# Slot tables of an expert layer: row numbers multiplied in by ACT in pieces, partition numbers by DVE

**Trace summary.** How to read it: one execution, slowest core, us unless ns; L and a number is a source line. 1 busy time by engine, 2 the same in 40 slices (tenths; PEclk the granted TensorE clock), 3 DMA queues, 4 the chain that set the end, 5 groups by cost and what they waited for, 6 DMA issues and landing times.

```text
span 844.8 us, 17815 instructions
## 1 busy us (share of the span) xinstructions
PE 704.0 (83%) x5146; PEld 336.8 (40%) x5147; DVE 546.5 (65%) x1195; ACT 530.1 (63%) x701; POOL 488.0 (58%) x382
## 2 busy tenths in 40 slices
PE   5687998999999999999999985824699998999600
PEld 2321222222222222222222213713598888888600
DVE  5686876788878878888788506879234333443276
ACT  5523887888889888898888776712333433343315
POOL 4473564465575655756657707016677777777662
PEclk9756999999999999999999997855799999999955
DMA  5444664332323323233232212400111211113254
GB/s 200 155 165 151 188 202 120 89 76 75 78 70 85 79 75 80 66 86 82 72 79 73 52 33 87 125 7 0 41 52 51 53 50 53 50 53 50 44 174 125
DMA packets 56181, 72.70 MB, mean 86 GB/s; under 512 B 14004, under 2 KB 37044, under 8 KB 55764
## 3 DMA queue, kind: packets, MB, share of 16 engines
q1 hardware_dynamic: 50228, 60.48, 25.2%
q0 software_dynamic: 5056, 10.36, 4.8%
q10 hardware_dynamic: 864, 1.45, 0.5%
HBM read 36.77 MB, written 18.45 MB: 65 GB/s over the span
## 4 chain that ended last, share of the span: by engine, by line
PE 68%; DVE 11%; DMA 7%; SPq 5%; ACT 4%; POOL 3%; issue 3%; ACTq 0%; DVEq 0%; POOLq 0%
PE bank L503 14%; PE bank L494 14%; PE bank L486 13%; PE bank L640 12%; PE bank L653 7%; DMA arena<-m_parts 2%; DVE wgate L1262 2%; PE bank L429 2%; DVE arena L1191 2%; SPq L267 1%; SPq L288 1%; DMA v_all<-first_norm,arena 1%; SPq L269 1%; ACT arena L787 1%; PE bank L625 1%
## 5 line engine op out<-in xcount | busy, mean ns | idle before, releaser
L1019 DVE TENSOR_REDUCE neg_max<-bank 128x1 f32<-128x512 f32 x512 | 330.0, 686 | 86.5 <-PE bank L421 85.4
L757 ACT ACTIVATE arena<-bank 128x1024 f32<-128x1024 f32 x256 | 260.7, 1023 | 68.3 <-PE bank L494 56.2
L421 PE MATMUL bank<-arena 48*128 48x512 bf16 x512 | 168.6, 401 | 3.8 <-DVE neg_max L1019 3.1
L868 POOL TENSOR_TENSOR l_buf<-e_buf,l_buf 128x1024 f32<-128x1024 f32 x32 | 75.3, 2354 | 154.3 <-ACT e_buf L715 154.3
L503 PE MATMUL bank<-arena 50*128 50x512 bf16 x512 | 155.4, 384 | 0.0
L494 PE MATMUL bank<-mask,fold 128*64 128x512 f16 x1024 | 137.9, 388 | 8.8 <-DMA arena<-m_parts 8.0
L486 PE MATMUL bank<-arena,v_cur 128*9 128x512 f32 x1024 | 133.9, 595 | 0.1
L1231 DVE SCALAR_TENSOR_TENSOR mask<-bank,mask 128x512 f32<-128x512 f32 x78 | 53.9, 691 | 113.6 <-ACT mask L820 113.6
L640 PE MATMUL bank<-e_buf,arena 128*128 128x256 f16 x936 | 117.0, 276 | 9.8 <-DVE mask L1231 6.1
L640 PEld LDWEIGHTS bank<-e_buf,arena 128*128 x936 | 91.2, 99 | 24.1 <-issue 13.2
L820 ACT ACTIVATE mask<-bank 128x512 f32<-128x512 f32 x78 | 46.6, 597 | 86.0 <-PE bank L640 86.0
(11 more groups left out here) (178 smaller groups left out, 717.5 us busy)
## 6 DMA issues: line engine op xcount, KB each, us to landing
mask<-arena SPq DMA_DIRECT2D x128, 128.0 KB, 2.3
arena<-qk_parts SPq DMA_DIRECT2D x60, 96.0 KB
wup<-expert_rows SPq DMA_DIRECT2D x16, 256.0 KB, 3.2
arena<-qk_parts SPq DMA_DIRECT2D x60, 64.0 KB
qk_parts<-arena SPq DMA_DIRECT2D x4, 768.0 KB, 4.3
qk_parts<-wup SPq DMA_DIRECT2D x4, 768.0 KB, 6.4
head_outputs<-o_sb SPq DMA_DIRECT2D x128, 18.0 KB
arena<-qk_parts SPq DMA_DIRECT2D x68, 32.0 KB
```

What stands on the lines that cost most here:

```text
L421: mm(sm[c % 2], qs[r][0:MROW, b * L + c * P:b * L + (c + 1) * P], ks[r][0:MROW, b * L:(b + 1) * L], start=True, stop=True).then_inc(S["sm_ ...
L757: A(probs[kc][:, half * 1024:(half + 1) * 1024], st[half][:], ACT.Exp, scale=TPMS).then_inc(S["exp_done"], 1)
L868: nc.gpsimd.tensor_tensor(l_buf[:], e_buf[par][:], l_buf[:], ALU.subtract).then_inc(S["mask_sub"], 1)
L1019: V.tensor_reduce(neg_max[:, r, c16:c16 + 1], sm[c16 % 2], AX.X, ALU.max, negate=True).then_inc(S["sm_done"], 1)
```

**Starting point.**

- three runs: 842.54, 843.65, 843.92 us
- profiled execution: 846.59 us, its span 844.8 us
- busy, share of the span: PE 83%, DVE 65%, ACT 63%, POOL 58%
- granted TensorE clock, mean: 0.901 of full speed
- busy from 570 to 580 us: PE 4.20, DVE 10.00, ACT 2.48, POOL 7.09 us; granted clock 0.50
- chain that ended last, by engine: PE 68%, DVE 11%, DMA 7%, ACT 4%, POOL 3%

**Computes.**

```python
x = layernorm(x + attention(x))          # 16 heads of 8, scores + 0.3 * log(mask + 1e-6)
logits = x @ wg.T + bg                   # 8 experts
vals, idx = top_k(logits, 2)
weights = softmax(vals scattered into -inf)
for e in range(8):
    g = x @ Wgate[e].T
    u = x @ Wup[e].T
    out = out + (g * sigmoid(g) * u) @ Wdown[e].T * weights[:, e:e + 1]
x = layernorm(x + out)
```

**Patch.** In each of the eight steps the product with the column's number moves from GpSimd (one instruction on 8 x 80 elements) to ACT (eight instructions on 80 elements, each with a constant scale). The product with the partition's number moves from ACT to DVE, which waits for its own `at_i` first and makes `at_j` afterwards. The semaphores keep their meanings: `row_ready` for the column numbers, `part_ready` for the partition numbers.

```diff
@@ ACT
             for k in range(2 * NT // OG):
                 act.wait_ge(S["tile_ready"], k + 1)
-                A(at_v[k % 3][:, :, 1, :], at_i[k % 3], ACT.Copy, scale=partition).then_inc(S["part_ready"], 1)
+                for m in range(OG):
+                    last = A(at_v[k % 3][:, m, 0, :], at_i[k % 3][:, m, :], ACT.Copy, scale=float(OG * k + m + 1))
+                last.then_inc(S["row_ready"], 1)
@@ GpSimd
-            pool.wait_ge(S["route_loaded"], 16)
-            for k in range(2 * NT // OG):
-                pool.wait_ge(S["tile_ready"], k + 1)
-                nc.gpsimd.tensor_tensor(
-                    at_v[k % 3][:, :, 0, :], at_i[k % 3],
-                    number1[:, OG * k:OG * (k + 1)].unsqueeze(2).broadcast_to([P, OG, EB]), ALU.mult
-                ).then_inc(S["row_ready"], 1)
@@ DVE
                 V.tensor_tensor(at_i[k % 3], iotat.unsqueeze(1).broadcast_to([P, OG, EB]),
                                 tile_of[:, ms].unsqueeze(2).broadcast_to([P, OG, EB]), ALU.is_equal
                                 ).then_inc(S["tile_ready"], 1)
+                dve.wait_ge(S["tile_ready"], k + 1)
+                V.tensor_scalar(at_v[k % 3][:, :, 1, :], at_i[k % 3], partition, None, ALU.mult
+                                ).then_inc(S["part_ready"], 1)
                 V.tensor_tensor(at_j[k % 3], iota_p.unsqueeze(1).broadcast_to([P, OG, P]),
                                 place[:, ms].unsqueeze(2).broadcast_to([P, OG, P]), ALU.is_equal
                                 ).then_inc(S["place_ready"], 1)
```

**Estimate beforehand.** The prediction took the vector engine's slot-table steps to bound the stage, 2.4 instead of 2.93 us each, with ACT releasing the last matmuls near 584.3 instead of 588.26; that 4 us, with no slack behind, gave 839.6 us, range 837.5 to 842.3.

**After the run.** Change in run time: -0.52%.

| | before | after |
|---|---|---|
| median of seven runs each | 843.99 us (842.54 to 846.44) | 839.46 us (838.73 to 842.38) |
| ratio, 95% interval | | 0.9948 (0.9929 to 0.9967) |
| profiled execution, its span | 846.59, 844.8 us | 841.26, 839.4 us |
| first tile compare to last matmuls' start | 564.58 to 588.26: 23.68 us | 564.17 to 582.64: 18.47 us |
| one step | 2.93 us | 2.29 us |

The ratio stands for a gain of 4.4 us (2.8 to 6.0). The stage, counted from the start of the first tile compare to the start of the last matmuls, is shorter by 23.68 - 18.47 = 5.21 us. Behind it nothing is lost: from the first gather to the end the span takes 844.8 - 591.88 = 252.9 us before and 839.4 - 586.27 = 253.1 us after.

A forecast was written before the change was run, and what follows sets the result against it.

The forecast's parts named there:

- All eight compares will take 0.82 us once GpSimd is out.: Slot-table stage: every 640-element tile compare takes 0.82 us, instead of 1.88 us in the steps after the first.
- never idle in the stage: Slot-table stage, kernel before: the vector engine (DVE) works without a pause through all eight steps, 2.93 us each.
- DVE's new product costs 0.3 to 0.75 us, likely 0.4; a step takes 2.4 us.: Slot-table stage: DVE's added 640-element multiplication makes a step 0.86 + 0.4 + 1.13 = 2.4 us; eight end at about 583.8.
- A piece on ACT costs up to 0.27 us, 2.2 us a step: Slot-table stage: eight 80-element pieces on ACT take 2.2 us per step, less than the vector engine's 2.4.
- The stage gets 4 us shorter.: End of slot-table stage: last matmuls released near 584.3 instead of 588.26, 4 us, with no slack behind.
- the forecast's sum: After the last compare: ACT needs 2.2 us, the vector engine 0.4 + 1.13; ACT releases the last matmuls near 584.3.
- The other side: pieces of 0.39 us make ACT the limit, 845.7 us.: Slot-table stage: constant scale saves ACT nothing, eight pieces take 3.1 us, last matmuls start at 590.3; chance of slower 0.04.

**Why the prediction held, and where its terms were off.**

**The cause, shown.** In the kernel before, DVE and GpSimd took turns: from the second step on, each step held DVE's two compares (the tile compare, which writes `at_i`, and the place compare, which writes `at_j`; 0.74 + 1.13 us from start to start) and 1.06 us in which DVE stood still for GpSimd's product, while the profile listed that wait as a compare of 1.88 us. Taking GpSimd out removes it: a step falls from 2.93 to 2.29 us although DVE has gained a product, and the stage, from the first tile compare to the start of the last matmuls, falls from 23.68 to 18.47 us. With GpSimd put back into the changed kernel, on a product of unrelated data that nobody waits for, a step takes 1.10 us more (3.39 us), the stage 27.20 us, and the kernel 848.1 us. With only GpSimd's row numbers moved to ACT, the stage falls from 23.68 to 17.05 us and the kernel takes 836.7 us against 844.1; with a GpSimd fill that reads nothing added to that in each step, the stage still takes 17.05 us and the kernel 837.16 us.

The Trainium skill, page "SBUF — State Buffer", section "Who interferes with whom", describes this pair: a DVE instruction with two inputs in SBUF contends with a GpSimd instruction that reads SBUF, not with one that only writes. The runs agree on both halves: a product beside it made the tile compare 1.88 us, a fill beside it left it at 0.82 us. For DVE's 2-port modes, which it lists for `tensor_scalar`, the page says that whoever issues first keeps the shared ports for the whole instruction and the other "**fully blocks**". DVE's partition product (the new `tensor_scalar`) went from 0.39 to 1.48 us beside GpSimd's product, which agrees with the blocking; that it runs in such a mode is not shown. Who goes first can't be read from the recorded starts here: DVE's row began 0.04 us before GpSimd's (570.07 and 570.11 us), and it was DVE that waited.

**The forecast**, 839.6 us with 837.5 to 842.3, against 839.46 measured. Its steps:

- *All eight compares will take 0.82 us once GpSimd is out.* Right, 0.818 us on average. The prediction only read it off the first step, where GpSimd was not yet at work, and did not say why. It also took DVE as never idle in the stage; the rows are unbroken, but 1.06 us of each step after the first is waiting.
- *DVE's new product costs 0.3 to 0.75 us, likely 0.4; a step takes 2.4 us.* The product measured 0.39 us, but the place compare's row starts 0.30 us after the product's, and the step came to 2.29 us.
- *A piece on ACT costs up to 0.27 us, 2.2 us a step; ACT is not the limit, but releases the last matmuls, 0.7 us after DVE would allow.* ACT was indeed not the limit, but the size was off and the release came from elsewhere: a piece's row takes 0.254 us, the rows overlap, and eight take 1.38 us, one start each (1.38 - 0.254) / 7 = 0.16 us. In the last step ACT was done at 582.44 and the place compare at 582.58 us, and it is the place compare that released the matmuls at 582.64. This is the mis-sized term; it had been set from the duration of a single instruction, not from the distance of starts.
- *The stage gets 4 us shorter.* It got 5.21 us shorter, 1.2 us more. Seven steps of 2.29 instead of 2.4 us give 0.8 us of that; from the start of the last compare to the last matmuls it took 2.43 us (580.21 to 582.64) where the forecast's sum has 2.9, which gives 0.5. That the median landed 0.1 us from the forecast is luck: with the stage's real 5.21 us the same sum gives 843.65 - 5.21 = 838.4 us, inside the range as well, and the interval of the measured gain, 2.8 to 6.0 us, holds both.
- *The other side: pieces of 0.39 us make ACT the limit, 845.7 us.* It did not come. That 0.39 us was the distance of starts of scalings of 128 elements with two per-partition operands, earlier in the kernel before; here pieces of 80 with a constant scale start every 0.16 us.

What the prediction did not see: the change is two moves, and the second is a loss beside the first. Moving the partition product from ACT to DVE adds 0.42 us a step to the busiest engine (1.87 to 2.29 us). In the kernel before, done alone, it lengthens the stage by 3.52 us, and the kernel takes 848.87 us against 844.1. In the changed kernel it still takes back 18.47 - 17.05 = 1.42 us of a gain of 6.63 us, since with both products on ACT a step takes 1.99 us. That 1.42 us is read from the stages of two traces; the intervals of the two kernels' times overlap.

**What to carry to other kernels.**

When a DVE instruction takes twice its usual time in steps where GpSimd works, compare ends, not durations: if one row ends about a bare instruction's length after the other (here 0.68 us, of 0.82), suspect that the two engines take turns, and test it by putting GpSimd's work back on data that nobody needs. Such a GpSimd instruction then costs DVE time as well, 1.06 us a step here: count it into DVE's step, and look for a third engine; one with many small constant-scale instructions can still be cheaper. For small instructions take the distance between starts as the price, and when a change moves two things, price each by what its new engine already has to do.

**What the runs showed that I had not expected.**

- GpSimd's product of 640 elements is listed with 2.17 us where it must wait for a place compare, and with 1.26 us where it need not. The wait for the turn is inside the row, on either engine.
- A DVE product of one half-precision input is held up as well beside GpSimd's product: 1.48 instead of 0.39 us. Its row ends 0.18 us after GpSimd's, less than the 0.39 us it needs alone, so its own row doesn't show a full turn; the step, longer by 1.10 us, does show the cost.
- The start of the stage differs by 3.7 us between the traces of the six kernels (560.90 to 564.58 us), with the code ahead of it unchanged, while the stage itself agrees to 0.01 us between kernels that should agree (17.05 us in both kernels with the two products on ACT, 27.20 us in both with GpSimd's product beside DVE's). A change of this size is read from the stage's length, not from one span.

Left open, and not tried: whether a fill on GpSimd would hold up DVE's one-input product, since the kernel with the fill has none; and whether it is the reading alone that makes GpSimd's product hold up DVE, since the fill differs from the product in its operation too.
